# Batch 0 first in the prelude, the neighbour swap on VectorE, and q and k stacks in two DMAs for each group

## The edit

Batch 0's steps come first on VectorE, ScalarE and TensorE. The swap of neighbours moves from GpSimd to VectorE (`rotate`). The style chain moves behind batch 0's projections on TensorE and behind `root(1, 1)` on ScalarE; `soft_a` and its two neighbours move to the end of VectorE's prelude. ScalarE loads its Gelu table with a first activation on ones, and `pack32` is loaded ahead of `angles`. The parts go to one DRAM tensor, in which the eight rows of a feature lie together, and a group's q and k stacks are read in one DMA of 128 partitions each, where there were two of 64. The order of the columns of Wq and Wk follows.

```diff
             def load_stack(group):
...
-                for stack, dram in ((q_st, q_dram), (k_st, k_dram)):
-                    source = dram[b].rearrange("r (g h c t) s -> g h r c (t s)", g=NH // HG, h=2, c=DH)
-                    for h in range(2):
-                        sp.dma_start(stack[64 * h:64 * h + 64, g, :, :].rearrange("p t s -> p (t s)"),
-                                     source[g, h]).then_inc(stack_in[g], 16)
+                heads = slice(2 * DH * g, 2 * DH * (g + 1))
+                for kind in range(2):
+                    source = qk_dram[b, kind, :, heads].rearrange("t x r s -> (x r) t s")
+                    sp.dma_start(qk_st[:, kind, g, :, :], source).then_inc(stack_in[g], 16)
...
             rotation(0)
-            swap(0)
             rotation(1)
-            swap(1)
...
+            act.dma_start(pack32[:, :], pack32_d).then_inc(in_p32, 16)
             act.dma_start(angles[:, :], ang_d.partition_broadcast(P)).then_inc(in_angles, 16)
-            act.dma_start(pack32[:, :], pack32_d).then_inc(in_p32, 16)
+            act.wait_ge(ones_set, 1)
+            act.activation(small[:, 56:57], ones[:, 0:1], ACT.Gelu)
...
             root(0, 0)
+            act.activation(silu_e, trig[:, 0:2], ACT.Exp, scale=-1.0).then_inc(silu_exp_done, 1)
+            root(0, 1)
+            root(1, 0)
+            affine(0)
+            split(0, 0, qk_float, part_hi)
+            split(0, 1, rest_ready, part_mid)
+            root(1, 1)
 
             act.wait_ge(in_late, 32)
...
-            root(0, 1)
-            root(1, 0)
-            affine(0)
-            root(1, 1)
-            split(0, 0, qk_float, part_hi)
-            split(0, 1, rest_ready, part_mid)
             affine(1)
             split(1, 0, qk_float, part_hi)
             split(1, 1, rest_ready, part_mid)
...
+            residual(0)
+            expert(0)
+            residual(1)
+            adapter_up(0)
+            expert(1)
...
+            adapter_up(1)
+            project(0)
 
             pe.wait_ge(in_p32, 16)
             steps = ((SE, W32["subj"], style_hot[0:SUBJ, :]), (P, W64["hyp_w1"], seT), (P, L["hyp_w2"], hid1),
...
+            project(1)
...
             def rotate(b):
...
+                for e in range(2):
+                    last = dve.tensor_tensor(o[:, :, :, e], z[:, :, :, 1 - e], w[:, :, :, e], ALU.mult)
+                link(last)
...
+            weigh_experts(0)
+            select(0)
+            subject()
             expert_out(0)
+            weigh_experts(1)
             adapter_out(0)
-            expert_out(1)
+            select(1)
+            normalise(0, 0)
...
-            normalise(0, 0)
             rotate(0)
+            expert_out(1)
+            normalise(0, 1)
+
+            dve.wait_ge(ada_done, 1)
...
             adapter_out(1)
-            normalise(0, 1)
...
             normalise(1, 0)
-            rotate(1)
             q_and_k(0)
-            normalise(1, 1)
             split(0, 0, part_hi, rest_ready)
             split(0, 1, part_mid, part_lo)
+            rotate(1)
             values_of(0)
+            normalise(1, 1)
+            q_and_k(1)
+            split(1, 0, part_hi, rest_ready)
+            split(1, 1, part_mid, part_lo)
+            values_of(1)
             dve.wait_ge(hyp_in, 6)
             dve.scalar_tensor_tensor(soft_a, gam, -1.0, gam, ALU.mult, ALU.max).then_inc(abs_ready, 1)
...
-            q_and_k(1)
-            split(1, 0, part_hi, rest_ready)
-            split(1, 1, part_mid, part_lo)
-            values_of(1)
```

More of the change, by code:

```diff
@@ L114, in build @@
         mixed_d = [nc.dram_tensor(f"mixed_rows{b}", (2 * S + SLOTS, D), F32).ap() for b in range(B)]
-        q_dram = nc.dram_tensor("q_parts", (B, PRODUCTS, D, S), BF16).ap()
-        k_dram = nc.dram_tensor("k_parts", (B, PRODUCTS, D, S), BF16).ap()
+        qk_dram = nc.dram_tensor("qk_parts", (B, 2, 2, D // 2, PRODUCTS, S), BF16).ap()
         early = sb("early", [P, width(EARLY)])
@@ L214, in build @@
         (ids_ready, trig_ready, sin_done, silu_exp_done, silu_ready, ada_done, ada_ready, sel_ready, down_done,
-         gelu_ready, expert_done, expert_ready, up_done, ones_ready, rot_ready, swap_done) = (
+         gelu_ready, expert_done, expert_ready, up_done, ones_ready, rot_ready) = (
             sem(n) for n in ("ids_ready", "trig_ready", "sin_done", "silu_exp_done", "silu_ready", "ada_done",
                              "ada_ready", "sel_ready", "down_done", "gelu_ready", "expert_done", "expert_ready",
-                             "up_done", "ones_ready", "rot_ready", "swap_done"))
+                             "up_done", "ones_ready", "rot_ready"))
         var_ready, rstd_ready, norm_ready = sems("var_ready"), sems("rstd_ready"), sems("norm_ready")
@@ L329, in write_parts @@
                 for level, arrived in enumerate((part_hi, part_mid, part_lo)):
-                    for kind, dram in enumerate((q_dram, k_dram)):
+                    for kind in range(2):
                         sp.wait_ge(arrived, 2 * b + kind + 1)
@@ L334, in write_parts @@
                                    else range(level, PRODUCTS, PARTS))
-                        dest = dram[b, rows_of.start:rows_of.stop:rows_of.step]
+                        dest = qk_dram[b, kind].rearrange("t x r s -> (t x) r s")
                         source = parts[b][:, kind, level:level + 1, :].to_broadcast([P, len(rows_of), S])
-                        sp.dma_start(dest.rearrange("r d s -> d r s"), source).then_inc(stacks_out[b], 16)
+                        sp.dma_start(dest[:, rows_of.start:rows_of.stop:rows_of.step, :], source
+                                     ).then_inc(stacks_out[b], 16)
             def load_stack(group):
                 b, g = group // (NH // HG), group % (NH // HG)
-                for stack, dram in ((q_st, q_dram), (k_st, k_dram)):
-                    source = dram[b].rearrange("r (g h c t) s -> g h r c (t s)", g=NH // HG, h=2, c=DH)
-                    for h in range(2):
-                        sp.dma_start(stack[64 * h:64 * h + 64, g, :, :].rearrange("p t s -> p (t s)"),
-                                     source[g, h]).then_inc(stack_in[g], 16)
+                heads = slice(2 * DH * g, 2 * DH * (g + 1))
+                for kind in range(2):
+                    source = qk_dram[b, kind, :, heads].rearrange("t x r s -> (x r) t s")
+                    sp.dma_start(qk_st[:, kind, g, :, :], source).then_inc(stack_in[g], 16)
             for u in range(RING):
@@ L565, in _ @@
             act.wait_ge(sin_done, 1)
-            act.activation(silu_e, trig[:, 0:2], ACT.Exp, scale=-1.0).then_inc(silu_exp_done, 1)
             def root(b, n):
@@ L571, in root, with affine, split @@
                 act.activation(rstd[:, half(b)], rstd[:, half(b)], ACT.Sqrt).then_inc(rstd_ready[b], 1)
-            root(0, 0)
+            def affine(b):
+                act.wait_ge(turned[b], 1)
+                act.wait_ge(ada_ready, 1)
+                act.activation(xt[:, tokens(b)], bank[(0, 4)[b]][:, :], ACT.Identity, bias=ada[:, 2 + b:3 + b],
+                               scale=ada[:, b:b + 1]).then_inc(affine_done[b], 1)
+            def split(b, level, arrived, done):
+                for kind in range(2):
+                    act.wait_ge(arrived, 2 * b + kind + 1)
+                    act.activation(parts[b][:, kind, level, :], qk_f[b][:, 2 * kind + level, :], ACT.Copy
+                                   ).then_inc(done, 1)
+            root(0, 0)
+            act.activation(silu_e, trig[:, 0:2], ACT.Exp, scale=-1.0).then_inc(silu_exp_done, 1)
[5 more added lines that the diff above has]
+            root(1, 1)
             act.wait_ge(in_late, 32)
-            ps = bank[6]
+            ps = bank[1]
             act.wait_ge(hyp_mm, 1)
@@ L587, in _ @@
             act.activation(bet, ps[:, 10:12], ACT.Identity, bias=L["sty_b2"][:, 1:2]).then_inc(hyp_in, 1)
-            def affine(b):
-                act.wait_ge(turned[b], 1)
-                act.wait_ge(ada_ready, 1)
-                act.activation(xt[:, tokens(b)], bank[(0, 4)[b]][:, :], ACT.Identity, bias=ada[:, 2 + b:3 + b],
-                               scale=ada[:, b:b + 1]).then_inc(affine_done[b], 1)
-            def split(b, level, arrived, done):
-                for kind in range(2):
-                    act.wait_ge(arrived, 2 * b + kind + 1)
-                    act.activation(parts[b][:, kind, level, :], qk_f[b][:, 2 * kind + level, :], ACT.Copy
-                                   ).then_inc(done, 1)
-            root(0, 1)
-            root(1, 0)
-            affine(0)
-            root(1, 1)
-            split(0, 0, qk_float, part_hi)
-            split(0, 1, rest_ready, part_mid)
             affine(1)
@@ L755, in _, with residual @@
                 pe.matmul(bank[b][0:A, :], C["down"], xt[:, tokens(b)], start=True, stop=True).then_inc(down_done, 1)
-            for b in range(B):
+            def residual(b):
                 for t in range(QT):
```

(81 more changed lines are left out.)

## What the kernel has to compute

```python
def L0(x, domain_id):                       # adapter
    hidden = gelu(x @ down_W.T + down_b)
    hidden = where(valid, hidden @ Wsel.T + bsel, hidden) + domain_emb[idx]
    return ln(hidden @ up_W.T + up_b + x) * ln_gamma + ln_beta
def L1(e, theta, phi):                      # rotation of neighbours
    return stack([x0 * ct + x1 * st, -x0 * st + x1 * ct, x2 * cp + x3 * sp, -x2 * sp + x3 * cp], -1)
def L2(src, mask, timestep, bias):          # attention and feed-forward
    scale, shift = split(silu(sin_emb(timestep)) @ W_ada + b_ada)
    x = ln(src) * (1 + scale) + shift
    q, k, v = x @ Wq + bq, x @ Wk + bk, x @ Wv + bv          # 16 heads of 8
    scores = where(mask, -inf, q @ k.T / sqrt(8) + bias)     # bias: 2 x 16 x 512 x 512
    x = x + softmax(scores) @ v @ Wo + bo
    return x + gelu2((ln(x) * g2 + beta2) @ W1 + b1) @ W2 + b2
def L3(x, subject_ids):                     # style, router, top 2 of 8 experts
    gamma, beta = split(mlp(mlp(subj_emb[subject_ids])))
    h = norm_over_tokens(ln(x) * ln_g + ln_b) * softplus(gamma) + beta
    return x + top2_experts(h)
```

## The kernel as it stood

| | before |
|---|---|
| median of 3 executions | 344.91 us (344.73 to 351.18) |
| the profiled execution, its own time | 345.02 us |
| its span in the profile | 343.1 us |
| busy: TensorE / VectorE / ScalarE / GpSimd | 263.2 / 216.5 / 179.8 / 172.5 us |
| chain that ended last, by engine | PE 48%, DVE 23%, DMA 13%, issue 6%, POOL 5%, ACT 4% |
| mean granted TensorE clock | 0.866 |

### Its profile

How to read it: one execution, slowest core, us unless ns; L and a number is a source line. 1 busy time by engine, 2 the same in 40 slices (tenths; PEclk the granted TensorE clock), 3 DMA queues, 4 the chain that set the end, 5 groups by cost and what they waited for, 6 DMA issues and landing times.

```text
span 343.1 us, 5385 instructions
## 1 busy us (share of the span) xinstructions
PE 263.2 (77%) x1770; PEld 181.9 (53%) x1770; DVE 216.5 (63%) x687; ACT 179.8 (52%) x380; POOL 172.5 (50%) x252
## 2 busy tenths in 40 slices
PE   3666538899999999988997779478999741298960
PEld 0363215545455455654473544378889631198950
DVE  3788778999999877878969973122553770026311
ACT  0711477999899999567936713022573410033530
POOL 4775006677677776454425428722432537705550
PEclk9955685999999999998998969859999975589995
DMA  6993757999898999995600004798000021772113
GB/s 206 347 387 127 245 177 267 334 342 301 292 313 266 341 245 170 322 384 178 233 1 3 0 3 140 240 389 344 19 28 12 31 77 54 265 290 65 38 46 92
DMA packets 41511, 65.29 MB, mean 190 GB/s; under 512 B 2723, under 2 KB 18956, under 8 KB 41484
## 3 DMA queue, kind: packets, MB, share of 16 engines
q1 hardware_dynamic: 37660, 54.46, 49.4%
q0 software_dynamic: 3488, 10.40, 8.2%
q10 hardware_dynamic: 336, 0.09, 0.1%
HBM read 55.20 MB, written 9.75 MB: 189 GB/s over the span
## 4 chain that ended last, share of the span: by engine, by line
PE 48%; DVE 23%; DMA 13%; issue 6%; POOL 5%; ACT 4%; SPq 1%; ACTq 0%; POOLq 0%; DVEq 0%
PE bank L836 14%; PE bank L847 8%; DVE ring L1184 6%; DMA xs<-sorted_rows 6%; PE bank L986 6%; PE bank L1000 5%; PE bank L826 4%; DVE zn L1086 3%; PE bank L887 2%; PE bank L893 2%; DVE stats L1071 2%; DVE bank L1175 2%; POOL sorted_rows L502 2%; PE bank L864 2%; POOL probs L474 2%
## 5 line engine op out<-in xcount | busy, mean ns | idle before, releaser
L488 POOL TENSOR_SCALAR ring<-ring,row_max 128x512 f32<-128x512 f32 x128 | 87.3, 693 | 73.9 <-DVE row_max L1184 73.9
L1184 DVE CUSTOM_DVE_ANT_0 ring<-bank,ring 128x512 f32<-128x512 f32 x128 | 82.9, 686 | 13.2 <-PE bank L826 12.1
L637 ACT ACTIVATE probs<-bank 128x512 f32<-128x512 f32 x128 | 71.2, 597 | 21.4 <-PE bank L836 20.9
L836 PE MATMUL bank<-early,ring 128*128 128x128 f32 x512 | 76.8, 295 | 5.0 <-ACT probs L637 3.6
L836 PEld LDWEIGHTS bank<-early,ring 128*128 128x128 f32 x512 | 58.9, 149 | 26.1 <-issue 13.5
L625 ACT ACTIVATE bank<-mask 128x512 f32<-128x512 uint8 x81 | 48.9, 606 | 14.8 <-DVE row_max L1184 14.1
L519 POOL DMA_INDIRECT mixed_rows<-ys,mixed_i x30 | 29.5, 984 | 41.9 <-ACT ys L726 21.2
L847 PE MATMUL bank<-probs,v_st 128*32 128x512 f32 x256 | 34.5, 618 | 0.3 <-ACT ctx_t L646 0.3
L1175 DVE TENSOR_SCALAR bank<-mask 128x512 f32<-128x512 uint8 x47 | 32.4, 688 | 0.0
L826 PE MATMUL bank<-qk_st 64*128 64x512 bf16 x128 | 27.1, 413 | 5.9 <-DMA qk_st<-k_parts 4.6
L726 ACT ACTIVATE ys<-bank,xs 128x128 f32<-128x128 f32 x30 | 11.0, 367 | 29.6 <-PE bank L1000 29.6
(11 more groups left out here) (223 smaller groups left out, 399.1 us busy)
## 6 DMA issues: line engine op xcount, KB each, us to landing
ring<-in_bias SPq DMA_DIRECT2D x32, 1024.0 KB, 7.8
w_own<-in_experts SPq DMA_DIRECT2D x8, 512.0 KB, 14.9
qk_st<-q_parts SPq DMA_DIRECT2D x16, 128.0 KB
qk_st<-k_parts SPq DMA_DIRECT2D x16, 128.0 KB
sorted_rows<-ff_a SPq DMA_DIRECT2D x2, 975.0 KB, 15.3
xs<-sorted_rows SPq DMA_DIRECT2D x6, 260.0 KB, 6.2
q_parts<-probs SPq DMA_DIRECT2D x4, 384.0 KB, 3.4
k_parts<-probs SPq DMA_DIRECT2D x4, 384.0 KB, 4.0
```

The lines of the kernel that those rows point to most:

```text
L488: pool.tensor_scalar(ring[:, slot, j, :], ring[:, slot, j, :], -1.0, row_max[:, n:n + 1], ALU.mult, ALU.add).then_inc(shift_done, 1)
L637: act.activation(probs[:, group % 2, j, :, qt * P:(qt + 1) * P], turned_ps[j % 2][:, :].rearrange("p (k q) -> p k q", k=QT), ACT.Exp, scal ...
L836: last = pe.transpose(turned_ps[j % 2][:, k * P:(k + 1) * P], ring[:, unit % RING, j, k * P:(k + 1) * P], ident)
L1184: dve.tensor_tensor_reduce(ring[:, slot, j, :], score_ps[j][:, :], ring[:, slot, j, :], 1.0, -3.0e38, ALU.add, ALU.max, row_max[:, n:n + 1 ...
```

## Measured

The kernel now needs 2.5% more time.

| | before | after |
|---|---|---|
| median | 346.13 us (4 executions, 344.73 to 351.18) | 353.63 us (4 executions, 352.95 to 356.49) |
| ratio, 95% interval | | 1.0246 [1.0158, 1.0334] |
| the profiled execution, its own time / span | 345.02 / 343.1 us | 353.46 / 351.7 us |
| busy: TensorE / VectorE / ScalarE / GpSimd | 263.2 / 216.5 / 179.8 / 172.5 us | 262.3 / 218.5 / 181.5 / 168.7 us |

What follows compares the result with a forecast made beforehand. Scores wait for group 0's stacks and for VectorE to finish batch 1's prelude: 34.8 + 4.4 + 4.3 + 1.9 + 3.8 + 4.4 + 0.4, about 54 us, moving everything behind by about 5 us; 350 us, range 345 to 354.

Steps and rivals of the forecast that it cites:

- A quicker stack can win little by itself: Start of the scores: batch 1's last prelude step ends at 47.14 us, the stack lands at 49.27 us, so only 2.1 us.
- The 34.8 us: Prelude, VectorE: forecast end of batch 0's split of q and k into parts, some 4 us sooner.
- Batch 1's path behind the split: Prelude: batch 1's steps queue after batch 0's split, so its v ends at about 54 us, against 47.14 us before.
- rotation with moments: Batch 1's rotation on VectorE with the swap there: about 4.4 us, an estimate, 4.97 us before.
- style chain: ScalarE and TensorE: 4.28 us, moved from an idle stretch to between batch 1's last root and its affine.
- turn and affine: Batch 1's prelude steps ahead of its q and k projections: about 1.9 us.
- projections: Batch 1's two projections in the prelude, 1.89 us each: 3.78 us, ending at 42.77 us before.
- from their end to the end of v: Batch 1's last prelude stretch, after its q and k projections: 4.37 us.
- small steps: Three small steps on batch 1's prelude path: 0.4 us together.
- Everything behind moves by about 5 us: After the prelude: VectorE's first bias addition goes from 49.94 to near 55 us, and all later work shifts equally.
- the softplus comes later: ScalarE, ahead of its own score bank seeds: the softplus is delayed too; no size given.
- The rival, a full TensorE clock in the prelude: Both pairs of projections and the style chain take about half; kernel not slower, near 344 us.

## Review

### Why the prediction was half right

The main cause of the loss is the order: with all of batch 0's steps ahead of batch 1's, batch 1's path came out longer, and VectorE and ScalarE can't seed the first score banks before it is done. The order put alone into the kernel before takes 354.38 us (ratio 1.0206 [1.0122, 1.0291]), and the changed kernel with batch 1's order put back takes 347.77 us (1.0052 [1.0003, 1.0100]), where the whole change takes 353.63 us (1.0246 [1.0158, 1.0334]). All that stays in this last kernel, the new stack DMAs, the swap on VectorE and the changed start, costs net at most 1% of the time.

The forecast was 350 us within 345 to 354 us, most likely within 2%, one chance in three of more. The time lies in the range, and the way it moved was forecast. Whether it stayed within 2% the interval leaves open. The size was missed: 8.4 us between the profiled executions (345.02 and 353.46), not 5.

- **A quicker stack can win little by itself.** Right. The stack was loaded sooner, the loads issued at 41.01 instead of 42.93 us, and the first score matmul at 55.82 us waited not for it but for VectorE's seed. The win was forecast too large: the split of batch 0's q and k was to end at 34.8 us and ended at 36.69 us, and before at 39.0 us. The 34.8 us came with no sum, and rows of the kernel before say otherwise: batch 0's projections ended at 32.81 us there, and batch 1's split ended 3.57 us behind its projections (42.77 to 46.34 us), which would make 36.4 us. A term that nobody foresaw is a stall of two VectorE steps from 23.08 to 24.89 us against GpSimd's fills; with the fills moved to the start it was gone, and the split ended at 35.81 us. Another can be read from the timelines, and was not tried: batch 0's affine step on ScalarE began at 28.80 us, behind batch 1's first square root (28.68 us), though its turn on TensorE had ended at 28.15 us.
- **Batch 1's path behind the split.** Its mechanism is right: rotation, style chain, turn, projections and v stand one behind the other. Forecast and measured in us: rotation with moments 4.4 and 4.25; style chain 4.3 and 3.96; turn and affine 1.9 and 1.9; projections 3.8 and 3.45; from their end to the end of v 4.4 and 4.35; small steps 0.4 and 0.2. That is 19.2 us forecast and 18.14 us measured. VectorE was to be free at about 54 us and was free at 54.83 us; that this is so near is in part luck, as the path began 1.9 us late and was 1.1 us shorter.
- **"Everything behind moves by about 5 us".** This step failed. It was read from VectorE's first bias addition alone, 49.94 to near 55 us. The second bias addition moved by 7.07 us (50.55 to 57.62), and so did the first scatter of tokens, 156 us later (206.93 to 213.97). Three terms make the missing 2 us. VectorE was free 0.83 us later than forecast. From there to its first bias addition, with a seed and a score matmul between, it took 1.52 us and not 1 us. And the second bias addition came 1.27 us behind the first, where it had come 0.61 us behind: only one of the first four score banks is seeded by VectorE, the other three are seeded by ScalarE, behind the softplus, and its first seed moved from 48.55 to 56.34 us, by 7.8 us. Before, the softplus lay hidden behind the wait for the stack; after, it was itself on the chain of waits. The forecast said in words that the softplus comes later and gave it no time. The 0.66 us that it cost are read from the timelines; no run moved it by itself.
- **The rest, about 1.5 us**, arose in the routed experts' stretch, 137.7 instead of 136.2 us; kernels that don't differ there took 136.3 to 138.4 us, so no cause in the change is shown for it.
- **The rival, a full TensorE clock in the prelude.** It did not come: the granted clock was 0.50, 0.67 and 0.51 in the three stretches of 10 us from 20 to 50 us, near the lower of its two levels (1.2 of 2.4 GHz) in two of them. The projections of the two batches took 3.52 and 3.45 us, where they took 3.78 us each before, so they were neither halved nor slowed.
- **Why neither move alone explains it.** The rotation alone put back won 1.27 us at the second bias addition, the style chain alone 0.35 us, both together, with the softplus's first step, 4.9 us. Each alone leaves the other to hold batch 1's turn. The style chain put back early also has a price of its own: it pushes the load of Sqrt's table (1.28 us) out of an idle stretch and onto batch 0's path.
- **The changed start won little.** With `pack32` loaded ahead of `angles`, VectorE began on the experts at 6.53 us (6.46 us before), as it then waited for the angles. ScalarE's first Gelu, its table loaded ahead, ran at 7.29 us (9.11 us before). Batch 0's first normalisation then began 0.86 us sooner (16.78 and 17.64 us) and its second, behind the stall, 0.35 us (25.38 and 25.73 us).

The Trainium skill's page "ScalarE: Activation LUTs", section "What ACT_TABLE_LOAD costs", gives about 1283 ns for a load of any set; the rows here have 1.28 us for each. The softplus needs two of them, one for the exponential and one for the logarithm, which is 2.56 of the 3.24 us from its last step of the split (ended at 53.10 us) to its first seed (56.34 us).

### What to carry to other kernels

Where one engine's program runs through both halves of the work before it begins the next stage, doing the first half first does not start that stage sooner: the last of both halves does, and its path has to be summed up step by step. Ask of each step that is moved behind another which idle stretch it filled before; a chain of small steps between two engines costs nothing in such a stretch, and its full length where a turn has to stand behind it. And read the delay at every engine that feeds the next stage: the one that was hidden behind another's wait may be the one that ends last now.

### What the runs showed of the hardware

Two VectorE steps, one of 128x4 elements that takes 0.17 us elsewhere, began at 23.08 and 23.16 us, after GpSimd had begun its first fill at 22.91 us, and ended together at 24.89 us, when its second fill ended (24.87 us). With the fills moved the steps took 0.17 and 0.73 us. So a small VectorE step can be held for as long as GpSimd's fills last, two in a row here. The Trainium skill's page "SBUF — State Buffer", section "Who interferes with whom", says of a VectorE instruction in a mode that uses both pairs of ports, which a `tensor_scalar` can enter, that it contends with GpSimd for the pair they share: "Whoever issues first gets the shared pair for the whole instruction; the other **fully blocks** (not throttle)." The trace agrees that the later one is held, but the hold lasted longer than the one instruction, over both fills, 1.8 us.

The other way round, GpSimd's steps of 128x32 elements for the rotation, 0.32 us each, took 0.74 to 0.84 us between 18.89 and 21.92 us, while VectorE ran the rotation and the swap of batch 0. That VectorE's steps are the reason is read from the timing alone; no run moved them. The GpSimd steps were off the path.
